# Small jobs in the fill banks of an attention kernel: read in the step that writes them, instead of one step later

## The edit

VectorE and ScalarE read a small job in the even step q in which TensorE does it, in place of step q + 1. This holds for V's transposes, the totals (recip), the row maxima (copy_max), the transposed reciprocals (r_copy) and the group averages. The place within a step is as before, behind the step's exp and p_hi on ScalarE and behind its row maximum and addition on VectorE. The TensorE, GpSimd and DMA programs are the same.

```diff
 ScalarE, per step q (i = q % 16)
@@
                         kind = chunk_at(q - 2, has_prev, has_next) if q > 1 else ("kq", 1, 0)
                         if kind is not None:
                             evacuate(n, q - 2, kind)
-                        if (v := vt_at(q - 1, has_next)) is not None:
-                            v_hi(n * PAIRS + v[0], v[0] % 2, v[1], 1 - chunk_bank(q - 2))
+                    elif (v := vt_at(q, has_next)) is not None:
+                        v_hi(n * PAIRS + v[0], v[0] % 2, v[1], 1 - chunk_bank(q - 1))
 VectorE, per step q (o = q % 8)
@@
-                    if o == 5:
+                    small = 1 - chunk_bank(q - 1)
+                    if o == 4:
                         if earlier:
-                            recip(H - 1, 1 - chunk_bank(q - 2), i < ST or pair_ahead)
+                            recip(H - 1, small, i < ST or pair_ahead)
                         if i < ST or pair_ahead:
-                            copy_max(H + 1, 1 - chunk_bank(q - 2))
-                    if o == 7 and earlier:
-                        r_copy(H - 1, 1 - chunk_bank(q - 2))
+                            copy_max(H + 1, small)
+                    if o == 6 and earlier:
+                        r_copy(H - 1, small)
@@
-                        if (v := vt_at(q - 1, has_next)) is not None:
-                            v_lo(n * PAIRS + v[0], v[0] % 2, v[1], 1 - chunk_bank(q - 2))
+                    elif (v := vt_at(q, has_next)) is not None:
+                        v_lo(n * PAIRS + v[0], v[0] % 2, v[1], small)
@@
-                        if q == GN_MEAN_AT + 1:
-                            deviations(n + 1, 1 - chunk_bank(GN_MEAN_AT - 1))
-                        if q == GN_VAR_AT + 1:
-                            group_variance(n + 1, 1 - chunk_bank(GN_VAR_AT - 1))
+                        if q == GN_MEAN_AT:
+                            deviations(n + 1, small)
+                        if q == GN_VAR_AT:
+                            group_variance(n + 1, small)
```

## What the kernel has to compute

```python
h = _group_norm(x, norm_w, norm_b)                       # 32 groups
qkv = jnp.einsum('nchw,oc->nohw', h, qkv_w) + qkv_b[None, :, None, None]
q, k, v = jnp.split(qkv, 3, axis=1)                      # each to (16, 8, 64, 1024)
attn = jnp.einsum('nhds,nhdt->nhst', q, k) * HEAD_DIM ** -0.5
attn = jax.nn.softmax(attn, axis=-1)
out = jnp.einsum('nhst,nhdt->nhds', attn, v).reshape(N, Cc, H, W)
out = jnp.einsum('nchw,oc->nohw', out, proj_w) + proj_b[None, :, None, None]
return out + x
```

## The kernel as it stood

| | before |
|---|---|
| median of 3 runs | 6550.89 us (6546.15 to 6561.09) |
| profiled execution, its own time | 6551.13 us |
| span of the profile | 6549.3 us |
| TensorE (PE) busy | 4962.5 us, 76% |
| VectorE (DVE) busy | 3392.8 us, 52% |
| ScalarE (ACT) busy | 2689.1 us, 41% |
| GpSimd (POOL) busy | 3156.7 us, 48% |
| mean granted TensorE clock | 0.864 of full speed |

### Profiler output for the unedited kernel

How to read it: one execution, slowest core, us unless ns; L and a number is a source line. 1 busy time by engine, 2 the same in 40 slices (tenths; PEclk the granted TensorE clock), 3 DMA queues, 4 the chain that set the end, 5 groups by cost and what they waited for, 6 DMA issues and landing times.

```text
span 6549.3 us, 71768 instructions
## 1 busy us (share of the span) xinstructions
PE 4962.5 (76%) x23360; PEld 3476.2 (53%) x23360; DVE 3392.8 (52%) x3640; ACT 2689.1 (41%) x2961; POOL 3156.7 (48%) x1366
## 2 busy tenths in 40 slices
PE   6777777777777777777877777777777777777786
PEld 4555555555555555555555555555555555555554
DVE  6555545455554555555455554554555545545443
ACT  3443434434344344443444434444344443434443
POOL 2454544545445444454544545455455444544544
PEclk8888888888888888888888888888888888888888
DMA  3001111111111111111111101111011111111111
GB/s 115 31 25 52 43 52 41 42 47 46 48 41 52 41 41 51 45 52 34 42 56 39 54 31 44 54 39 54 31 49 49 39 54 31 53 46 39 38 43 58
DMA packets 153567, 301.54 MB, mean 46 GB/s; under 512 B 48592, under 2 KB 58064, under 8 KB 153168
## 3 DMA queue, kind: packets, MB, share of 16 engines
q1 hardware_dynamic: 153168, 296.49, 13.8%
HBM read 253.37 MB, written 42.47 MB: 45 GB/s over the span
## 4 chain that ended last, share of the span: by engine, by line
PE 66%; DVE 14%; issue 13%; ACT 2%; POOL 2%; SPq 1%; DVEq 1%; DMA 1%; ACTq 0%; POOLq 0%
PE ps_f L475 25%; PE ps_s L577 17%; PE ps_o L605 15%; DVE total L865 7%; PE ps_f L553 4%; PE ps_x L590 3%; DVE x_max L838 3%; POOL p_lo L1095 1%; DVE V L878 1%; ACT prob L712 1%; DVE QK L871 1%; SPq L324 1%; PE ps_f L538 1%; DVE gvar L949 1%; POOL a_lo L1114 1%
## 5 line engine op out<-in xcount | busy, mean ns | idle before, releaser
L1095 POOL TENSOR_TENSOR p_lo<-prob,p_hi 128x1024 fp32r<-128x1024 f32 x1024 | 2676.6, 2615 | 3109.8 <-ACT p_hi L719 3105.9
L838 DVE TENSOR_REDUCE x_max<-ps_x 128x2 f32<-128x1024 f32 x1024 | 1254.4, 1225 | 2636.4 <-PE ps_x L590 2630.2
L712 ACT ACTIVATE prob<-ps_s 128x1024 f32<-128x1024 f32 x1024 | 1049.2, 1025 | 3251.0 <-PE ps_s L577 3248.1
L475 PE MATMUL ps_f<-h_hi,w_ring 128*128 128x512 f32 x3024 | 1303.5, 474 | 938.7 <-DVE rT L901 340.5
L475 PEld LDWEIGHTS ps_f<-h_hi,w_ring 128*128 128x128 f32 x3024 | 653.4, 216 | 1254.2 <-issue 483.5
L865 DVE TENSOR_TENSOR total<-total,prob 128x1024 f32<-128x1024 f32 x768 | 1098.4, 1430 | 30.9 <-ACT prob L712 30.3
L577 PE MATMUL ps_s<-QK 64*128 64x512 f32 x6144 | 1085.2, 461 | 28.8 <-issue 22.3
L719 ACT CAST p_hi<-prob 128x1024 fp32r<-128x1024 f32 x1024 | 1073.7, 1049 | 37.7
L605 PE MATMUL ps_o<-p_hi,V 128*128 128x512 f32 x2048 | 950.6, 464 | 94.0 <-POOL p_lo L1095 91.0
L605 PE MATMUL ps_o<-p_lo,V 128*128 128x512 f32 x2048 | 926.4, 452 | 0.0
L577 PEld LDWEIGHTS ps_s<-QK 64*128 64x128 f32 x6144 | 556.9, 206 | 518.0 <-issue 447.9
(11 more groups left out here) (110 smaller groups left out, 3428.9 us busy)
## 6 DMA issues: line engine op xcount, KB each, us to landing
w_ring<-w_scr SPq DMA_DIRECT2D x251, 512.0 KB, 3.8
x_t<-x SPq DMA_DIRECT2D x64, 512.0 KB, 4.6
R<-r_scr SPq DMA_DIRECT2D x256, 128.0 KB, 2.9
res<-x SPq DMA_DIRECT2D x120, 256.0 KB, 3.0
out<-res SPq DMA_DIRECT2D x120, 256.0 KB, 2.8
m_row<-m_T SPq DMA_DIRECT2D x1024, 0.5 KB, 1.7
x<-x SPq DMA_DIRECT2D x17, 512.0 KB, 4.4
U<-x SPq DMA_DIRECT2D x16, 512.0 KB, 3.3
```

What stands on the lines that cost most here:

```text
L475: last = nc.tensor.matmul(bank, w(wh, k), mov[:, k, cols], start=(k == 0 and j == 0), stop=(k == KT - 1 and j == 2))
L712: nc.scalar.activation(prob[:, t], ps_s[:], ACT.Exp).then_inc(exp_done, 1)
L838: nc.vector.tensor_reduce(x_max[:, :, tile, th], ps_x[:], AX, ALU.max).then_inc(xmax_done, 1)
L1095: nc.gpsimd.tensor_tensor(p_lo[:, i % 2], prob[:, i % ST], p_hi[:, i % 2].bitcast(fp32), ALU.subtract).then_inc(p_lo_done, 1)
```

## Measured

The edit saved 24.7% of the run time.

The kernel takes 4937.62 us (median of 4 runs, 4934.88 to 4939.32) against 6555.99 us before (4 runs, 6546.15 to 6565.3): a ratio of 0.753, with a 95% interval of 0.752 to 0.754.

A forecast was written before the change was run, and what follows sets the result against it. TensorE bounds the kernel, stopped by a ps_f bank whose readers come only in the odd step. 64 pairs at 67 us (4,290 us), about 100 us for the ends and 200 us for new waits give 4,590 us, range 4,400 to 4,880.

The forecast's parts named there:

- what bounded the kernel: TensorE waits for a bank of ps_f after the odd step's scores: 1,308 us in 369 waits, all of which should go.
- the clock: After a 4 us stop the granted clock falls from 1.00 to 0.60 over 4 us; without stops it should stay high.
- the step sum: 16 x 3.9 us, 2 x 1.8 us for totals, about 1 us for transposes: 67 us per pair, 4,390 us with both ends.
- the term for new waits: About 200 us added for waits at the quicker pace: the chunk's own copies, GpSimd's p_lo subtraction with bursts, and busy VectorE.
- GpSimd's bursts: The p_lo subtraction on GpSimd with its bursts, named within the about 200 us for new waits, with no size of its own.
- the suspects: Sources of the about 200 us of new waits, in order: the chunk's own copies, p_lo on GpSimd with its bursts, VectorE.
- The chunk's own copies: Done only about 0.3 us before the next claim of their bank; named first within the about 200 us for new waits.

## Afterwards

### Why the prediction was right in cause and short in time

**Right: what bounded the kernel.** The forecast said that TensorE stood still because the readers of small jobs were queued behind work of the odd step. Before, the waits for V, the transposed maxima and the transposed reciprocals were 622.7, 345.2 and 340.5 us; after, 58.8, 4.2 and none that is listed. Those for the group averages, 96.6 us, went with them. This is the main cause of the 1,618 us, with the clock that rose when the stops went. Over 63 of the 64 pairs TensorE's idle time went from 1,503 to 365 us, and what lies above idle time and undisturbed steps, mostly low clock, from 673 to 203 us: 1,138 and 470 us, the 1,608 us that these pairs gained.

**Shown by undoing it in parts.** With V's two readers alone put back the kernel took, in one run, 5519.0 us, 581 us more than with the change, and V's wait was 606.7 us. With V's alone moved it took, in one run, 5940.95 us, 1,003 us more than with the change, and the other waits were 355.0 and 340.8 us. The two parts make 1,584 of the 1,618 us.

**Sharper than the forecast: it is the place in the queue.** With all readers left in the old, odd step, but put first in it, ahead of exp and the row maximum, the kernel took 4943.53 us, the changed kernel's time. One step sooner is one way to get in front of the instructions that wait for TensorE's next scores; it is not needed for itself. Before, TensorE could not claim the bank until readers had run that stood behind its own newest work.

**Right: the step sum.** The forecast added undisturbed steps to 67 us per pair and 4,390 us in all. Measured in the kernel after, the undisturbed steps make 66.2 us per pair; with 4,170 us for 63 pairs and 195 us for the rest of the span the floor is 4,365 us.

**Wrong: the term for new waits.** The forecast allowed about 200 us for waits that come up at the quicker pace. What came up measured 568 us over 63 pairs: 365 us of idle time and 203 us of rest. The allowance was too small for the first and held nothing for the second. It named GpSimd's bursts without pricing them: each image has four a_lo pairs (subtractions for the low part of the attention output, 2.5 us each) and four h_lo tiles (the same for the normalised input, 2.4 us before, about 3.2 us after), ahead of p_lo (the low part of the probabilities, which TensorE needs in every step) in GpSimd's queue, in steps that had become 3.86 us with 2.6 us of p_lo in them already. With these subtractions cut to 8 columns the kernel took 4654.69 us, 283 us less, and the wait for p_lo went from 203.6 to 48.6 us. With the subtractions whole, but behind p_lo, it took 4826.25 us: 111 us came from the place alone, and of what stayed 92 us is a stop of some 6 us per image for the last h_lo. In the kernel before, TensorE waited 91.0 us for p_lo; with V's stops alone put back this wait was 112.3 us. That other stops give GpSimd time to catch up fits both, but was not tried by itself.

The second part is the clock. The forecast held that it would stay high and put nothing in the sum for it. It rose to 0.952, not to 1, because stops that are left still lower it. Behind a 3.54 us stop for p_lo the granted clock was 0.50 for about 12 us, and matmuls of 512 columns started 0.42 us apart in place of 0.23 us. In the kernel with the bursts cut, the idle time fell by 163 us and this rest by 103 us. The Trainium skill, page "TensorE: Matmul & The Clock Gate", section "What's actually happening", names two states of the clock, 1.2 and 2.4 GHz. By these 512 columns take an estimated 0.43 and 0.21 us; the trace agrees with the first and shows 0.02 us more than the second.

**Wrong in the weights of the suspects.** The chunk's own copies, which the forecast named first, cost little: TensorE's waits for them at V's transposes are 36.3 us, all of them once per image. They come in step 18, where the norm's chain of small VectorE operations stands in front; the kernel in which V's readers alone moved, and the group averages were read in the old place, does not have them. The first three of these (L934, L936, L937), on 128 x 16 elements, took 1.7 us together before and 3.5 us after: in the new place the product L936 ran from 2873.89 to 2876.18 us beside a p_lo of GpSimd from 2873.74 to 2876.14 us. VectorE, which the forecast named last, makes these 36.3 us and most of the 58.8 us left for V: two stops per image, where a normalisation and then an addition that falls beside a p_lo (2.5 to 3.1 us in place of 1.2) stand ahead of V's reader.

**Not forecast: the turn of the image loop.** TensorE waits 46.2 us in 14 times for "issue" (a time in which the profile shows nothing that it waited for), all but one of them at the step from one image to the next, 3 to 4 us each; before it was 22.3 us in 12 times. Its cause stays open. Where TensorE has just stood 2.7 us for the transposed reciprocals in the last step of an image, as in the kernel before, it is 0.3 to 1.7 us or none; in the six kernels with these stops gone it is 2.8 to 4.1 us at each of 13 turns.

**Open.** With the subtractions and the normalisation both cut the kernel took 4591.57 us, and about 240 us above the floor remain (162 idle, 77 rest). TensorE's largest waits in its trace are p_lo (47.2 us), the loop turn (45.9 us) and the two stops behind the norm's small operations and V (35.3 and 30.9 us); none of them was tried by itself.

### What to carry to other kernels

When an engine waits for a buffer, look at what stands in front of the buffer's reader in the reader's own queue. If that is an instruction waiting for newer work of the engine that waits, move the reader ahead of it; which step it then counts to is of no importance. When a stop of some microseconds per step goes away, price every burst of the side engines against the new, shorter step (work already there, plus burst, against 3.86 us here), and price the low clock behind the stops that stay at about half of their length (673 us for 1,503 us of idle time before, 203 for 365 after). A burst moved behind the urgent work is good only until its own consumer is due. And look at which instructions of two side engines lengthen each other when they overlap: here half a us earlier or later decided whether TensorE stopped for 2 us.

### What the hardware showed unexpectedly

A short VectorE instruction can be long for a reason that lies outside of it. Normalising 8 columns took 2.35 us beside a p_lo of GpSimd, and ended with it; the norm's 128 x 16 product took 2,154 ns on average after and 175 ns before, when it was the operation ahead of it, L934, that was long (1,374 ns, and 174 ns after). These waits show as busy time of VectorE, not as idle time: its additions took 1,430 ns on average before and 1,530 ns after, at the same size, and GpSimd's h_lo 2.4 and 3.2 us. These readings agree with the Trainium skill, page "SBUF — State Buffer", section "Terms": VectorE and GpSimd arbitrate for one pair of ports, which one of them holds for a whole instruction. Row maxima, which read ps_x, kept 1,225 ns in both kernels.

The clock's cost was about 0.4 us per microsecond of stop over the whole change (470 to 1,138 us), but 150 us for the 430 us of idle time that V's readers brought back (0.35), 336 us for the 670 us of the other, shorter and more frequent stops (0.50), and 103 us for the 163 us that went with GpSimd's bursts (0.63). Shorter stops cost more clock for their length than long ones in these kernels. The clock also stayed low far longer than a stop lasted: 12 us at 0.50 behind 3.54 us, with TensorE busy throughout.
